# A Mamba block and an eight-expert feed-forward: starting, ending and the tail of the last expert done in smaller pieces

## The chip, the cores and the metric

One core of a Trainium2 chip runs the whole kernel. The metric is device time in microseconds (us). All arithmetic is float32, apart from small counting products in bfloat16.

## The reference

The input x is 2 sequences of 2048 tokens with 256 channels. Two stages follow each other, each closed by a residual and a layer norm.

```python
xn = (x - mu) * rsqrt(var + 1e-5) * norm_w + norm_b
xi, z = split(xn @ in_proj_w.T)                # 512 channels each
xc = silu(causal_conv4(xi) + conv_b)
dt, B, C = split(xc @ x_proj_w.T)              # 1, 16, 16 columns
delta = softplus(dt * dt_w + dt_b)
h[t] = exp(delta * A) * h[t-1] + delta * B * xc    # 512 channels x 16 states
y = (sum_n h * C + xc * D_skip) * silu(z)
x = layernorm(2 * x + y @ out_proj_w.T)
gates = softmax(x @ router_w + router_b)       # 8 experts, top 2, 640 slots each
x = layernorm(x + sum_e gate_e * (gelu(x @ w1_e + b1_e) @ w2_e + b2_e))
```

A token that finds its expert full gets nothing from it.

## The kernel before

The 4096 tokens are cut into 8 sections (`NSEC`) of 512. A section has 64 steps (`STEPS`): one for each of 16 states `n` and each of 4 channel groups `g` of 128. In a step `make_u` (L942) transposes the 4 tiles of `uT` into one of two PSUM banks, VectorE scans along time (`scan`, L1214), GpSimd multiplies two steps' `h` with the broadcast row of C (`make_ch`, L568), and TensorE adds the product, transposed back, to four PSUM banks (`add_y`, L951). ScalarE makes the decays (L674, up to 6 steps ahead) and `uT` (L684), of which GpSimd makes one tile in eight (L556).

What is left of the work is spread over these steps by a table written out by hand: `PLAN` for sections 0 to 6 and `LAST_PLAN` for section 7. Within section c the next section f = c+1 is prepared (`xi`, `conv`, `xp`, `dt`, `z`, `dxT`), section b = c-1 is finished (`ygT`, `out`, `residual`, `x1`), and section r = c-2 is routed and its rows are scattered to expert slots in memory (`choose`, `count`, `place`, `dispatch`). All of these products use two shared PSUM banks in turn, in the order of `unit_order`: a unit can start once the unit two places before it has been read out (`open_bank`). For `dt`, the first row of `bt` (of `xc @ x_proj_w`) is spread to 128 partitions by a product with a row of ones (L1004). ScalarE (`soft_abs`, L766) and VectorE (`keep_relu`, L1234) both read this bank, four times each, and the bank is free after the last of VectorE's. The unit two places behind it is the first `z` product (L1017).

Before section 0 a prologue prepares section 0 and normalises section 1, stage by stage over all groups. GpSimd's first transfer writes the empty pattern over all 5.2 MB of expert slots. After section 7 an epilogue finishes section 7: gate, `ygT` (L1032), `out` (L1041), statistics, `x1` (L718), `x1T`, `rt` (L1059), `choose` to `dispatch` (L597). Then the experts run one after the other, each with an up projection (L1188), gelu (L919) and a down projection (L1199); each tile of 128 results gets its bias and gate (L1443, L1446) and is added by an indirect transfer with accumulation to `y_rows` in memory (L655). The last pass waits for all of these, reads `y_rows` back in 8 pieces, normalises them (VectorE statistics, GpSimd power, ScalarE L925) and writes the output.

## Time before, and how its profile is read

The median of 3 runs is 1380.57 us (1378.71 to 1382.34). The profiled execution took 1385.24 us, of which 1383.4 us is the span of its instructions.

| stage | from, us | to, us | length, us |
|---|---|---|---|
| prologue, to the first scan | 0 | 85.5 | 85.5 |
| section 0 | 85.5 | 195.9 | 110.4 |
| sections 1 to 6 | 195.9 | 903.8 | 707.9 |
| section 7 | 903.8 | 1004.8 | 101.0 |
| epilogue, to the first up projection | 1004.8 | 1060.4 | 55.6 |
| eight experts | 1060.4 | 1351.5 | 291.1 |
| last scatter and final pass | 1351.5 | 1383.4 | 31.9 |

The stages follow each other, so their lengths add up to the span. The granted clock of TensorE is 1.00 at 2.4 GHz and 0.50 at 1.2 GHz. Before about 36 us the profile holds no record of the clock and prints 1.00, although products of 512 columns there last twice as long as later ones.

### The profile page before, as it was taken

The page shows a single profiled execution, that of the slowest core. Times are in us where ns is not written, and L with a number is a line of the kernel's source. Part 1 is how long each engine was busy: PE and PEld are TensorE (multiplying, and loading weights), DVE is VectorE, ACT ScalarE, POOL GpSimd, SP SyncE. Part 2 cuts the span into 40 slices and gives each one's busy share as a digit, 9 for nine tenths or more (in the row PEclk, how much of TensorE's full clock was granted, in tenths as well). Part 3 has the DMA queues.
Part 4 walks back from the last instruction along what each step waited for, and adds up shares of the span by engine and source line. Part 5 has one row for each costly group of instructions (what it writes and reads, how often), then busy time and mean ns, then how long its engine had stood idle before and what let it go on. Part 6 is the DMA issues. An engine that isn't in the chain of part 4 may idle for free. (4 is left out here: it accounts for less than half of the span.)

```text
span 1383.4 us, 19205 instructions
## 1 busy us (share of the span) xinstructions
PE 1188.9 (86%) x6960; PEld 915.5 (66%) x6960; DVE 873.3 (63%) x1221; ACT 915.8 (66%) x1567; POOL 869.3 (63%) x554
## 2 busy tenths in 40 slices
PE   1778899989989988998998899788764999999990
PEld 0356677757757866775776687587652777777770
DVE  1358788788988889888788888998820111111114
ACT  1579889889979988898898898888621111111114
POOL 1148597677798889779878978989932222212123
PEclk9999899999999999999999999999976999999995
DMA  8100021002113110311301211132102322333318
GB/s 233 62 31 33 31 77 47 32 31 78 46 55 85 47 51 36 92 38 44 92 31 46 72 39 41 44 140 93 39 23 75 71 80 61 83 95 91 92 18 253
DMA packets 61278, 94.30 MB, mean 68 GB/s; under 512 B 9376, under 2 KB 48053, under 8 KB 61056
## 3 DMA queue, kind: packets, MB, share of 16 engines
q1 hardware_dynamic: 50912, 78.60, 17.4%
q0 software_dynamic: 10272, 14.47, 5.1%
q8 instruction: 56, 0.92, 0.3%
q14 instruction: 38, 0.31, 0.1%
HBM read 70.98 MB, written 27.63 MB: 71 GB/s over the span
## 5 line engine op out<-in xcount | busy, mean ns | idle before, releaser
L568 POOL TENSOR_TENSOR ch<-h,c_bc 128x1024 f32<-128x1024 f32 x256 | 606.7, 2382 | 121.8 <-DVE h L1214 115.5
L1214 DVE TENSOR_TENSOR_SCAN h<-decay,carry,banks 128x512 f32<-128x512 f32 x384 | 479.5, 1269 | 75.2 <-PE banks L942 58.3
L674 ACT ACTIVATE decay<-delta,nega 128x512 f32<-128x512 f32 x512 | 360.6, 714 | 65.4 <-DVE h L1214 62.2
L942 PEld LDWEIGHTS banks<-ident,uT 128*128 128x128 f32 x2048 | 245.3, 144 | 206.1 <-issue 121.3
L942 PE MATMUL banks<-ident,uT 128*128 128x128 f32 x2048 | 323.9, 283 | 50.4 <-DVE h L1214 24.1
L951 PE MATMUL banks<-ident,ch 128*128 128x128 f32 x2048 | 309.8, 277 | 5.2 <-POOL ch L568 5.1
L951 PEld LDWEIGHTS banks<-ident,ch 128*128 128x128 f32 x2048 | 245.4, 144 | 6.1 <-POOL ch L568 6.1
L655 POOL DMA_INDIRECT y_rows<-eo_w,gidx x40 | 61.8, 1544 | 240.8 <-DVE eo_w L1446 235.5
L919 ACT ACTIVATE hid<-banks,b_sb 128x640 f32<-128x640 f32 x64 | 50.8, 794 | 245.1 <-PE banks L1188 245.1
L1214 DVE TENSOR_TENSOR_SCAN h<-decay,banks 128x512 f32<-128x512 f32 x128 | 152.5, 1210 | 44.2 <-PE banks L942 37.8
L684 ACT ACTIVATE uT<-dxT_odd,bcT 128x512 f32<-128x512 f32 x224 | 152.9, 710 | 0.0
L684 ACT ACTIVATE uT<-dxT_even,bcT 128x512 f32<-128x512 f32 x224 | 152.7, 710 | 0.0
L1443 DVE TENSOR_TENSOR eo<-banks,b_bc 128x256 f32<-128x256 f32 x40 | 17.0, 425 | 128.1 <-PE banks L1199 128.1
L1017 PE MATMUL banks<-in_sb,xnT 128*128 128x512 f32 x128 | 73.1, 673 | 26.3 <-DVE delta L1234 26.1
L987 PE MATMUL banks<-xi,conv_diag 128*128 128x512 f32 x192 | 95.3, 593 | 0.0
L546 POOL TENSOR_TENSOR xi<-delta,xc 128x512 f32<-128x512 f32 x32 | 46.0, 1448 | 63.3 <-DVE delta L1242 63.3
L976 PE MATMUL banks<-xnT,in_sb 128*128 128x512 f32 x128 | 65.9, 625 | 19.2 <-ACT xnT L723 19.2
L597 POOL DMA_INDIRECT slot_rows<-rows,slot x64 | 64.2, 1002 | 19.7 <-issue 13.1
L1188 PE MATMUL banks<-xgT,w_even 128*128 128x320 f32 x256 | 72.1, 441 | 1.0 <-DVE xgT L1431 1.0
L1199 PE MATMUL banks<-w_odd,hid 128*128 128x256 f32 x320 | 70.1, 380 | 1.9 <-ACT hid L919 1.9
L1199 PE MATMUL banks<-w_even,hid 128*128 128x256 f32 x320 | 70.1, 380 | 1.4 <-ACT hid L919 1.4
L1188 PE MATMUL banks<-xgT,w_odd 128*128 128x320 f32 x256 | 70.1, 432 | 0.0
(140 smaller groups left out, 1343.1 us busy)
## 6 DMA issues: line engine op xcount, KB each, us to landing
c_bc<-c_rows SPq DMA_DIRECT2D x64, 512.0 KB, 3.7
w_even<-in_w_dram SPq DMA_DIRECT2D x8, 1024.0 KB, 9.1
w_odd<-in_w_dram SPq DMA_DIRECT2D x8, 1024.0 KB, 7.9
slot_rows<-rows POOLq DMA_DIRECT2D x1, 5160.0 KB, 25.9
xg<-slot_rows SPq DMA_DIRECT2D x8, 645.0 KB, 4.5
x_in<-in_x_dram SPq DMA_DIRECT2D x8, 512.0 KB, 6.5
xb<-in_x_dram SPq DMA_DIRECT2D x8, 512.0 KB, 7.9
y_rows<-rows SPq DMA_DIRECT2D x8, 512.0 KB, 6.5
```

What stands on the lines that cost most here:

```text
L568: pool.tensor_tensor(ch[:, j % RC, :, :], h[:, k % RH:k % RH + 2, :], c_bc[:, q % RB, n % 2:n % 2 + 1, :].to_broadcast([P, 2, SEC]), ALU.m ...
L597: pool.indirect_dma_start(slot_rows[:, :], bass.IndirectOffsetOnAxis(ap=slot[:, i, k:k + 1], axis=0), rows[:, i, k, :], None, bounds_check ...
L674: act.activation(decay[:, k % RD, :], delta[:, c % 2, g, :], ACT.Exp, scale=nega[:, n % NST, g:g + 1]).then_inc(decay_done, 1)
L684: act.activation(uT[:, n % 2, i, :], dxT[c % 2][:, i, :], ACT.Copy, scale=bcT[:, c % 2, i, 1 + n % NST:2 + n % NST]).then_inc(uT_act, 1)
L942: mm = pe.transpose(u_ps[k % 2][:, tcol(i)], uT[:, n % 2, i, g * P:(g + 1) * P], ident[:, :])
L951: mm = pe.matmul(y_ps[i][:, g * P:(g + 1) * P], ch[:, j % RC, k % 2, tcol(i)], ident[:, :], is_transpose=True, start=False, stop=(k % STEP ...
L976: mm = pe.matmul(bank, in_sb[:, k, g * P:(g + 1) * P], xnT[:, k, :], start=(k == 0), stop=(k == KD - 1))
L987: mm = pe.matmul(bank, conv_diag[:, g, j, :], xi[:, g, j:j + SEC], start=(j == 0), stop=(j == HALO - 1))
L1017: mm = pe.matmul(bank, xnT[:, k, tcol(i)], in_sb[:, k, DI:], start=(k == 0), stop=(k == KD - 1))
L1188: mm = pe.matmul(banks[:, 2 * (m % 2) + a, 0:HALF], w1_sb[e % 2][:, kd, m * P:(m + 1) * P], xgT[:, e % 2, kd, a * HALF:(a + 1) * HALF], st ...
L1199: mm = pe.matmul(banks[:, 4 + (ST * e + t) % 2, 0:DIM], hid[:, m, t * P:(t + 1) * P], w2_sb[e % 2][:, m, :], start=(m == 0), stop=(m == HG ...
L1214: dve.tensor_tensor_scan(h[:, k % RH, :], decay[:, k % RD, :], u_ps[k % 2], start, ALU.mult, ALU.add).then_inc(scans, 1)
```

## The change

- Prologue. The clearing of the expert slots moves from the start to step 20 of section 0. The input projection's weights are loaded by ScalarE's queue, the small parameters get semaphores of their own, and the statistics of section 1 come before the convolution. Forty transposes of the identity run on TensorE at the start (`keep_warm`). Channel groups are taken in the order 2, 3, 0, 1: the convolution of groups 2 and 3 is done by VectorE, that of 0 and 1 by TensorE. The dt row goes to two banks that the recurrence does not use yet, and the first `dxT` goes to the four banks of y, from where ScalarE makes the first `uT` directly. Only 2 of the 6 first decays come before it.
- dt's row. In sections 1 to 7 it is no longer spread by a product. `spread_dt` on the SyncE queue stores it to memory and loads it back broadcast to all partitions, into `soft[:, 3]`. `keep_relu` goes; ScalarE writes `dt * dt_w + dt_b` to `delta` instead (`soft_input`) and `make_delta` takes its maximum with 0.
- Half banks. Products of `xi`, `conv`, `xp` and `z` with 512 columns become two of 256, and `out` is issued one product at a time, so that the plan can place smaller pieces. `PLAN` and `LAST_PLAN` are new.
- Buffers. `ch` has 6 places for pairs of steps and not 4; the broadcast C rows have 2 and not 4, each good for 8 steps.
- Section 7. ScalarE makes all of `uT`. The last two steps' products with C are made by VectorE, one by one.
- Epilogue. Gate, transposes, projection, statistics, scale and `x1` go tile by tile, with banks of their own; `x1T` and the routing go by halves of the section. `x1` is made by VectorE. After the last count, 130 transposes of the identity run on TensorE. The first expert's rows are loaded in two parts by two queues and transposed into two pairs of banks.
- Final pass. It starts once the first 7 experts' results have landed and writes all rows while expert 7 is computed. The tokens of expert 7 are then redone: GpSimd gathers their rows of `y_rows`, VectorE adds the expert's weighted result, takes the statistics and normalises tile by tile, and GpSimd scatters the rows over the output, once the whole of it has been written.

```diff
-RC = 4
-RB = 4
+RC = 6
+RB = 2
...
-def by_pool(n):
-    return (n + 1) // 2
+def pool_makes(n):
+
+    return n % 2 == 1 and n // NST != LAST
...
+            def spread_dt(f):
+
+                sp.dma_start(dt_rows[f:f + 1, :], bt[0:1, :]).then_inc(dt_stored, 16)
+                store_c(f)
+                sp.wait_ge(dt_stored, 16 * f)
+                sp.dma_start(soft[:, DG - 1, 0:SEC], dt_rows[f, :].partition_broadcast(P)).then_inc(dt_in, 16)
...
-                for j in range(4):
-                    load_c(8 * c + RB + j)
...
+                for j in range(STEPS // 8):
+                    if c < LAST and 8 * j <= PLAN["take_xp"][0] < 8 * (j + 1):
+                        wait_emptied(sp, "xp", f)
+                        spread_dt(f)
+                    if 8 * c + RB + j < ALL // 8:
+                        load_c(8 * c + RB + j)
...
-            sp.wait_ge(added, 16 * ST * EXPERTS + 16)
+            sp.wait_ge(added, 16 * ST * LATE + 16)
...
+                    if c == 0 and k == 20:
+                        clear_slots()
...
+            def late_rows(t):
+
+                pool.wait_ge(lo_done, t + 1)
+                pool.indirect_dma_start(
+                    out[:, :], bass.IndirectOffsetOnAxis(ap=gidx[:, LATE % 2, t:t + 1], axis=0),
+                    lo[:, t, :], None, bounds_check=TOK - 1, oob_is_err=False).then_inc(late_out, 16)
...
+            for s in range(FT + 2):
+                all_rstd(s)
+            late_rstd(0)
+            all_rstd(6)
+            late_rstd(1)
+            all_rstd(7)
+            late_rstd(2)
+            late_rstd(3)
+            pool.wait_ge(out_stored, 16 * (NT // FT))
+            late_rows(0)
+            late_rows(1)
+            late_rstd(4)
+            for t in range(2, ST):
+                late_rows(t)
...
+            def soft_input(f, g):
+                act.activation(delta[:, f % 2, g, :], dt_row(f), ACT.Identity, bias=dtb_sb[:, g:g + 1],
+                               scale=dtw_sb[:, g:g + 1]).then_inc(input_done, 1)
...
+            def keep_warm(bank, times):
+
+                for _ in range(times):
+                    pe.transpose(bank[:, 0:P], ident[:, :], ident[:, :])
...
-            def project_z(f, i, k):
-                bank = bank_of("z", f, i)
-                if k == 0:
+            def project_z(f, i, piece):
+                bank, h, k = bank_of("z", f, i), piece // KD, piece % KD
+                if piece == 0:
                     open_bank("z", f, i)
-                mm = pe.matmul(bank, xnT[:, k, tcol(i)], in_sb[:, k, DI:], start=(k == 0), stop=(k == KD - 1))
-                if k == KD - 1:
+                mm = pe.matmul(bank[:, half_of(h)], xnT[:, k, tcol(i)], in_sb[:, k, DI + h * HALF_SEC:DI + (h + 1) * HALF_SEC],
+                               start=(piece == 0), stop=(k == KD - 1), skip_group_check=True)
+                if piece == 2 * KD - 1:
                     mm.then_inc(filled, 1)
...
-            def keep_relu(f, g):
-
-                dve.wait_ge(abs_done, DG * (f + 1))
-                mm = dve.tensor_scalar(delta[:, f % 2, g, :], bank_of("dt", f), dtw_sb[:, g:g + 1],
-                                       minus_dtb[:, g:g + 1], ALU.mult, ALU.max)
```

## Rows read from the trace of the kernel before

**Rows 1.** Windows by stage: busy us (instructions) of five engines, clock, DMA

```profile
0.00:85.50 85.50, 41.11 (x108) 19.75 (x109) 20.38 (x53) 34.18 (x60) 12.13 (x26) 0.93 0.41 120
...
313.90:432.70 118.80, 109.14 (x717) 83.38 (x716) 103.34 (x130) 106.20 (x189) 98.60 (x60) 0.99 0.18 59
903.80:1004.80 101.00, 85.15 (x657) 76.20 (x656) 88.28 (x129) 80.56 (x130) 93.13 (x60) 0.97 0.27 92
1004.80:1060.40 55.60, 22.45 (x105) 18.68 (x104) 11.01 (x44) 8.53 (x14) 20.25 (x24) 0.63 0.18 61
1060.40:1351.50 291.10, 287.79 (x1222) 226.98 (x1222) 42.93 (x98) 50.84 (x64) 60.22 (x39) 0.99 0.29 71
1351.50:1383.40 31.90, 0.00 (x0) 0.00 (x0) 14.22 (x74) 15.82 (x32) 11.64 (x17) 0.54 0.86 271
```

**Rows 2.** Timeline to the first scan: start, duration, work, idle before

```profile
8.35 2.07 ACT L710 ACTIVATE x_in<-x_in,shift,rstd 128x256 f32<-128x256 f32 x4 [0.66 <-POOL shift L535]
...
28.93 0.26 ACT L801 ACTIVATE aexp<-alog_sb 128x64 f32<-128x64 f32 x1 [18.41 <-DMA dtb_sb<-in_dt_b_dram]
...
31.05 9.90 PE L976 MATMUL banks<-xnT,in_sb 128*128 128x512 f32 x16 [18.55 <-ACT xnT L723]
...
40.78 10.47 PE L987 MATMUL banks<-xi,conv_diag 128*128 128x512 f32 x24
...
56.63 0.59 ACT L756 ACTIVATE bt<-banks 33x512 f32<-33x512 f32 x1 [2.53 <-PE banks L996]
...
65.23 6.30 POOL L546 TENSOR_TENSOR xi<-delta,xc 128x512 f32<-128x512 f32 x4 [56.92 <-DVE delta L1242]
...
73.99 0.60 ACT L779 ACTIVATE dxT_even<-banks 128x512 f32<-128x512 f32 x1 [2.85 <-PE banks L1025]
...
76.83 2.54 ACT L684 ACTIVATE uT<-dxT_even,bcT 128x512 f32<-128x512 f32 x4
...
85.54 2.33 DVE L1214 TENSOR_TENSOR_SCAN h<-decay,banks 128x512 f32<-128x512 f32 x2 [9.70 <-PE banks L942]
```

**Rows 3.** Windows of the recurrence line alone, steps 40 to 47, section 2

```profile
386.60:393.60 7.00, 5.01 (x4) 1.00 0.24 72
393.60:405.70 12.10, 5.10 (x4) 0.86 0.11 38
```

**Rows 4.** Waits, 100 to 965 us: total, times, longest

```profile
PEld banks L1017 <- DVE delta L1234: 22.2, 7, 3.7
```

**Rows 5.** DMA issues, whole run: count, KB each, median us to landing

```profile
c_bc<-c_rows SPq DMA_DIRECT2D x64, 512.0 KB, 3.7
...
slot_rows<-rows POOLq DMA_DIRECT2D x1, 5160.0 KB, 25.9
...
slot_rows<-rows,slot POOLq DMA_INDIRECT x64, 2.3
```

**Rows 6.** Groups on GpSimd in section 7: busy us, mean ns

```profile
L597 POOL DMA_INDIRECT slot_rows<-rows,slot x9 | 9.1, 1008 | 2.6 <-issue 1.6 <-POOL rows L587 0.9
L556 POOL TENSOR_TENSOR uT<-dxT_odd,bcT 128x512 f32<-128x512 f32 x8 | 8.3, 1039 | 0.0
```

**Rows 7.** Chain that ended last, between the last scan and the experts

```profile
1009.79 1.98 PE banks L951 x8
...
1016.38 7.05 PE banks L1041 x32
...
1031.68 3.56 PE banks L1059 x16
...
1051.18 4.57 DMA xg<-slot_rows
```

**Rows 8.** Windows: two stretches in a row in section 7

```profile
975.40:978.70 3.30, 3.30 (x18) 3.30 (x16) 2.56 (x2) 2.48 (x4) 3.30 (x2) 0.50 0.02 5
978.80:983.40 4.60, 4.33 (x35) 3.61 (x34) 4.37 (x4) 4.20 (x7) 4.60 (x3) 1.00 0.00 0
```

**Rows 9.** Timeline of the final pass, ScalarE's part

```profile
1364.25 15.82 ACT L925 ACTIVATE yo<-yt,nmr,frstd 128x256 f32<-128x256 f32 x32 [30.35 <-DVE nmr L1452]
```

More of the change, by code:

```diff
@@ L42 @@
 RH = 8
[L43 to L44 removed]
+RC = 6
+RB = 2
 LAG = 6
+HALF_SEC = SEC // 2
 LAST = NSEC - 1
+LATE = EXPERTS - 1
 PLAN = {
[L51 to L61 removed]
@@ L110, in unit_order @@
                 order += [("rt", b) for j in due(c, k, "rt_b")] + [("cnt", b) for j in due(c, k, "cnt_b")]
-    order += [("ygT", LAST, i) for i in range(QT)] + [("out", LAST, i) for i in range(QT)]
-    order += [("x1T", LAST, k) for k in range(KD)] + [("rt", LAST), ("cnt", LAST)]
+    order += [("rt", LAST), ("cnt", LAST)]
     return order
@@ L879, in _ @@
                             take_xp(f)
+                        for j in due(c, k, "input"):
+                            soft_input(f, j)
                         for j in due(c, k, "abs"):
@@ new lines, in last_route @@
+            def last_route(half):
+                bank = bank_of("rt", LAST)
+                if half == 0:
+                    open_bank("rt", LAST)
+                pe.wait_ge(last_x1T_taken, half + 1)
+                for i in (2 * half, 2 * half + 1):
+                    for k in range(KD):
+                        mm = pe.matmul(bank[:, i * EXPERTS:(i + 1) * EXPERTS], x1T[:, k, tcol(i)], rw_sb[:, k, :],
+                                       start=(k == 0), stop=(k == KD - 1))
+                if half == 1:
+                    mm.then_inc(filled, 1)
```

655 lines of the change are left out of this document (438 added, 217 removed).

## The prediction

> **What bounds the kernel now.** I read the windows by stage first [rows 1]. They show one long chain of stages. Only in the experts is TensorE full (287.8 of 291.1 us), and there the change touches no product. In a section of the steady part four engines are nearly full: TensorE 109.1, ScalarE 106.2, VectorE 103.3 and GpSimd 98.6 of 118.8 us; what is lost is lost by their waiting for each other. In section 7 GpSimd is first, with 93.1 of 101.0 us. In the prologue, the epilogue and the final pass no engine is half busy, save ScalarE just so in the last: these 85.5 + 55.6 + 31.9 = 173.0 us are latency. So I took the rest from views in order of time: the timeline of the prologue [rows 2], the recurrence within a section [rows 3], the waits [rows 4], the transfers [rows 5], and the chain after the last scan [rows 7].
>
> **The prologue, up to bt.** ScalarE stands for 18.4 us until 28.9 us for the last small parameter, and the scale of xn is behind that wait, so the projection begins at 31.05 [rows 2]. These small transfers share the engines with the clearing of the slots, 5.2 MB that take 25.9 us [rows 5]. The change takes the clearing away and waits for norm_w and norm_b alone. x is normalised at 10.4 us [rows 2]; with two transposes and two copies more, the projection can begin at about 12.4. Its 8 products take 9.9 us now; at the convolution's rate (10.47 us for 12 products, 0.87 each) [rows 2] 7.0 us, so to 19.4. The convolution by TensorE is halved to 6 products, 5.2 us, the other half lying beside it on VectorE (8 operations of some 0.7 us); with copies and a wait for section 1's normalisation in ScalarE's queue I put its end at 24.8, the last silu at 26.3, after a table load and the exponential of A the copy to bt's end at 28.9. Today it ends at 57.2 [rows 2]. Gain 28.3 us.
>
> **From bt to the first scan.** Today that takes 85.5 - 57.2 = 28.3 us. Softplus on ScalarE stays as it is. What goes: the z products that stand ahead of dxT (dx ends at 71.5, the first dxT is copied at 74.0: 2.4 us), the copy of dxT before uT (74.0 to 76.8: 2.9 us), and the normalisation and transposes of section 1 between the end of uT at 79.4 and its transposes at about 84.4 (5.0 us) [rows 2]. Together 10.3 us, so the first scan starts at 28.9 + 18.0 = 47, and the prologue saves **38.5 us**. Its bounds: if VectorE's share of the convolution or the small loads are late, they can give back 15 us (half of the 31 us before the projection today); nothing can give more than some 3 us beyond the sum.
>
> **Section 0.** Four decays and the copies of xn (about 3 us on ScalarE) now come after the first uT, and the clearing starts at step 20, beside loads that have 8 steps to land. Against that stands what every section gains (below). Net **1 us**.
>
> **Sections 1 to 6.** The recurrence takes 7.0 us for steps 40 to 43 and 12.1 us for the next four [rows 3]: about 5 us lie there. The waits name the cause: TensorE's z product stands 22.2 us in 7 times for L1234 [rows 4], VectorE's four readings of the dt bank, and make_u is queued behind it in TensorE's order. The change removes the bank's unit, the four readings (some 3 us of VectorE) and the product of ones (1.1 us of TensorE). It adds four activations at 0.64 us, as the four of uT [rows 2], 2.5 us on ScalarE, just where softplus already makes it late. Next to be late is therefore ScalarE: 106.2 + 2.5 = 108.7 us is a floor near which a section won't come. Smaller pieces cost next to nothing: the 32 instructions of out, with 256 columns, take 7.05 us [rows 7], so two halves of one product (4 instructions) 0.88 us against 0.87; for 32 products a section 0.3 us. Bounds of the gain for each section: nothing, if ScalarE's burst takes the place of VectorE's; 8.8 us, if it comes to 110. I take 4.5 of the 5.1 us, since smaller pieces and a longer ch ring also help elsewhere: 6 x 4.5 = **27 us**. This is the least certain term.
>
> **The detour by memory.** A broadcast load of C lands in 3.7 us [rows 5]; the store of 2 KB ahead of it I put between 1.8 and the same 3.7: 5.5 to 7.4 us, three or four steps of 1.84 us. The plan leaves six (take_xp at 40, the first input at 46); ScalarE runs ahead by one or two, and a load of C can stand before it on SyncE's queue. Covered, I say, at nothing; uncovered it costs up to 4 us a section, with decays and uT queued behind it on ScalarE.
>
> **The ring of C rows.** Two places of 8 steps: a load is issued when the place is free, and has 14.7 us to land against 3.7 [rows 5]. Nothing.
>
> **Section 7.** GpSimd's 8 uT go to ScalarE, 8.3 us of the engine that is full [rows 6]; ScalarE has room (80.6 of 101.0). VectorE at 88.3 and TensorE at 85.2 [rows 1] are next, so not all of it comes out: **6 us**, between 3 and 8.
>
> **The epilogue.** Counted from the last scan's end at 1004.8. VectorE makes the last two products in 1.5 us, so the last add_y ends at +2.1; now it is at +7.0 (1011.8). Gate and transposes of the first tile and its copy end at +4.1; the 32 instructions of out then take 7.05 us [rows 7], to +11.2. Statistics, rstd and x1 of the last tile follow in 2.6 us, to +13.8; half of the x1T and rt work remains behind that, 2.5 us where rt alone now takes 3.56 [rows 7]: +16.3. Today rt ends at 1035.2, +30.4. From there to the landing of the slots nothing changes (15.9 us, to +32.2). The first expert's load takes 4.57 us [rows 7]; cut in two, about 4.0; its transposes into separate banks and the two copies side by side take 2.3 us for the 4.7 of today. Up projection at +38.5 where it was at +55.6: 17.1 us. It also starts at 2.4 GHz if the warming works; today the granted clock is 0.63 over the epilogue and 0.99 over the experts [rows 1], so expert 0 begins at 1.2 GHz, worth some 2 us, of which I take half. **18 us**, between 8 and 20.
>
> **The final pass.** Today the end lies 31.9 us behind the last down product [rows 1]. Of this ScalarE's 32 normalisations are 15.8 us [rows 9]. The change puts them, in ScalarE's order, right behind expert 7's last gelu, where the down products begin, whose 80 instructions take 17.6 us at 0.22 each. So they end 1.8 us before the last product does. The last piece of the output lands 3.3 us after them (today 1380.1 to 1383.4) [rows 1, 9], 1.5 us behind that product. From here GpSimd is the path: two scatters at 1.3 us (1.0 and 0.3 of issue) [rows 6], one power with its addition (put at as much), three scatters (3.9), and of the landing of 2.3 us [rows 5] the 1.3 behind the issue: 1.5 + 2.6 + 1.3 + 3.9 + 1.3 = 10.6 us. The last tile's own path (bias, sum, statistics, power) is over before its turn. That would be 21.3 us; since every piece of yo has to follow closely I take **20 us**, between 15 and 22.
>
> **Sum.** 38.5 + 1 + 27 + 6 + 18 + 20 = 110.5 us. Against the profiled execution that gives 1385.2 - 110.5 = 1274.7, against the median of the runs, 4.7 us lower, 1270.1. I say 1272.
>
> **Rivals.** *ScalarE takes over (8%).* For: it is at 106.2 already, gets 2.5 more in four steps. Against: VectorE and TensorE are freed there. The sections keep their length: 1272 + 28 = 1300. *The detour isn't covered (8%).* 4 us x 7 sections: 1300. *The sections gain more (15%).* The new plan's small pieces take out the other peaks as well, down to 110 us: 21 + 3 us more, 1248. *The prologue is late (10%).* 15 us given back: 1287.
>
> *The warming stays slow (5%).* 130 transposes at half speed (0.22 us; 8 take 1.98 with the end of the last [rows 7]) take 28.6 us where 17 are there until the first expert's rows land: some 11 us late, 1283. The trace speaks against it: in a stretch of section 7 with nothing but transposes on TensorE the granted clock is 0.50 [rows 8], it is 1.00 in the stretch right behind it, and no other product came between. The Trainium skill (TensorE: Matmul & The Clock Gate, Part 4: PE-mode transpose) says that a transpose doesn't count as activity for the clock; by it the gain of the clock wouldn't come either. Here the trace disagrees, since the clock rose on transposes.
>
> *Slower (3%): C rows late.* The ring has two places, and each of 62 loads would hold GpSimd, then TensorE. To eat 110.5 us each has to be 1.8 us late, so to land in 16.5 us. The clearing, at 25.9 us, shows that a queue can be so slow, but all loads median 3.7 [rows 5]. *Nothing comes of it (2%)*: the stages that aren't full turn out bound elsewhere.
>
> **Chances and range.** The forecast has 49%, 1260 to 1284 by itself. A change within 0.3% (4 us) can't be told from none. The range 1250 to 1302 takes in ScalarE, the detour, the prologue and the warming, and leaves out half of the larger gain and the last two cases. Faster 95%, same 2%, slower 3%.
>
> **What would show it.** The first scan at 47 us; steps 44 to 47 of a section at 7 to 8 us, no wait of L1017's successor for VectorE, section lengths of 114 us (above 117: ScalarE or its wait for dt's row is the bound, and ScalarE's idle time before the new input tells which); section 7 at 95; 38 us from the last scan to the first up projection, with a granted clock of 1.00; expert stage unchanged at 291; the end 12 us behind the last down product. Wrong would be, above all, the 27 us of the sections.

## The result, and the profile after

The kernel after takes 1314.30 us, median of 4 runs (1313.63 to 1316.15), against 1380.66 for the kernel before on the same chip (4 runs): a ratio of 0.952, 95% interval 0.9505 to 0.9538. It is faster, as forecast, but by 66 us and not by 109; the time lies outside the range of 1250 to 1302. The profiled execution took 1316.15 us, its span 1313.7.

The windows by stage of the kernel after, cut where its stages meet: length, busy us (instructions) of TensorE, weight loads, VectorE, ScalarE, GpSimd, then clock, DMA share, GB/s.

```profile
0.00:50.60 50.60, 41.57 (x183) 32.27 (x184) 24.24 (x64) 28.09 (x48) 10.28 (x26) 0.90 0.28 83
50.60:159.10 108.50, 95.94 (x675) 84.45 (x673) 83.73 (x84) 103.03 (x181) 89.04 (x46) 0.95 0.30 88
159.10:273.00 113.90, 104.47 (x751) 92.29 (x750) 93.61 (x101) 107.05 (x189) 91.12 (x50) 0.99 0.15 50
273.00:391.90 118.90, 109.29 (x780) 98.20 (x779) 103.03 (x125) 108.72 (x192) 98.73 (x61) 0.96 0.19 61
869.10:967.40 98.30, 84.07 (x660) 74.02 (x657) 88.19 (x129) 85.22 (x138) 84.02 (x50) 0.98 0.34 105
967.40:1011.20 43.80, 35.41 (x237) 32.05 (x235) 14.05 (x49) 7.40 (x17) 18.36 (x23) 0.84 0.15 42
1011.20:1300.50 289.30, 285.98 (x1222) 225.87 (x1222) 60.50 (x184) 66.49 (x96) 73.07 (x65) 1.00 0.38 106
1300.50:1313.70 13.20, 0.00 (x0) 0.00 (x0) 2.20 (x6) 0.00 (x0) 6.11 (x7) 0.62 0.18 63
```

Beside the same stages of before [rows 1], and beside the terms of the sum:

| stage | before | after | gain | forecast |
|---|---|---|---|---|
| prologue | 85.5 | 50.6 | 34.9 | 38.5 |
| section 0 | 110.4 | 108.5 | 1.9 | 1 |
| sections 1 to 6 | 707.9 | 710.0 | -2.1 | 27 |
| section 7 | 101.0 | 98.3 | 2.7 | 6 |
| epilogue and experts | 346.7 | 333.1 | 13.6 | 18 |
| final pass | 31.9 | 13.2 | 18.7 | 20 |
| sum | 1383.4 | 1313.7 | 69.7 | 110.5 |

Of the 40.8 us that are missing, 29.1 are in sections 1 to 6. There the reader sees a section 2 of 118.9 us where it had 118.8, with ScalarE at 108.72 us instead of 106.20, 2.5 us more, as costed. Yet section 1 is short, 113.9 us where it had 118.0, and it is the only one of the six in which no rows are dispatched.

The windows of the recurrence line alone, four steps each from step 40 of section 2, say where the time sits; those of before first, which go on where [rows 3] end.

```profile
405.80:414.40 8.60, 4.98 (x4) 1.00 0.20 61
414.40:421.20 6.80, 5.11 (x5) 1.00 0.11 39
```

The kernel after, steps 40 to 59:

```profile
346.30:351.00 4.70, 4.70 (x4) 1.00 0.37 137
351.00:357.20 6.20, 4.92 (x6) 1.00 0.28 74
357.20:367.70 10.50, 4.98 (x5) 0.87 0.17 63
367.70:379.40 11.70, 4.90 (x5) 0.79 0.06 23
379.40:386.00 6.60, 5.09 (x5) 0.80 0.22 82
```

Steps 44 to 47 fell from 12.1 to 6.2 us: the wait for the dt bank is gone, as forecast. Steps 40 to 43 fell too, from 7.0 to 4.7. But steps 48 to 55 rose from 15.4 to 22.2 us, and steps 36 to 39, by the starts of their scans, from 7.4 to 8.8. The gain came, and most of it was given back within the next eight steps.

The timeline of the kernel after in these steps: start, duration, work, and in brackets the idle time before it.

```profile
363.10 3.80 DVE L1460 SCALAR_TENSOR_TENSOR delta<-delta,xi 128x512 f32<-128x512 f32 x2
363.56 2.79 POOL L630 TENSOR_TENSOR ch<-h,c_bc 128x1024 f32<-128x1024 f32 x1
...
366.50 1.09 PE L1092 MATMUL banks<-ident,uT 128*128 128x128 f32 x4 [3.83 <-ACT uT L795]
...
368.88 0.67 DVE L1460 SCALAR_TENSOR_TENSOR delta<-delta,xi 128x512 f32<-128x512 f32 x1
369.46 1.27 DVE L1435 TENSOR_TENSOR_SCAN h<-decay,carry,banks 128x512 f32<-128x512 f32 x1
369.55 0.97 POOL L659 DMA_INDIRECT slot_rows<-rows,slot  x1 [0.30 <-issue]
...
370.54 2.51 POOL L605 TENSOR_TENSOR xi<-delta,xc 128x512 f32<-128x512 f32 x2
370.65 5.26 DVE L1460 SCALAR_TENSOR_TENSOR delta<-delta,xi 128x512 f32<-128x512 f32 x1
...
372.99 2.36 POOL L630 TENSOR_TENSOR ch<-h,c_bc 128x1024 f32<-128x1024 f32 x1
...
377.04 1.26 DVE L1435 TENSOR_TENSOR_SCAN h<-decay,carry,banks 128x512 f32<-128x512 f32 x1
```

Two things delay the scans. I call them A and B.

**A.** TensorE stands 3.83 us for `uT`: ScalarE is busy with the burst of `soft_input`, abs, exponential and logarithm, and `uT` is queued behind it. **B.** `make_delta` (L1460), an operation of VectorE with two operands in SBUF, takes 0.67 us at 368.88, and 5.26 us at 370.65, where GpSimd runs two `dx` and one `ch` without a pause. It ends 0.56 us behind that `ch` (375.91 against 375.35), so nearly the whole 5.26 us are waiting. The scan of step 54 is queued behind it on VectorE, and comes 7.6 us after the scan before. A smaller wait of the same kind lies ahead of step 52: of the two operations from 363.10 on the first takes 1.04 us and the second 2.83, and it ends 0.55 us behind the `ch` of 363.56.

The line of `make_delta` by itself in the kernel after: count, then minimum, median and maximum in ns.

```profile
L1460 DVE SCALAR_TENSOR_TENSOR delta<-delta,xi x28: 666/854/5557, 135.1 to 847.2; 128x512 f32<-128x512 f32 x28
```

The same line in the kernel before:

```profile
L1242 DVE SCALAR_TENSOR_TENSOR delta<-delta,dtb_sb,xi x32: 718/1664/2979, 64.4 to 880.9; 128x512 f32<-128x512 f32 x32
```

The reader sees that operations of this line were long already, up to 2979 ns for one of 718, and that its median was over twice its minimum. I hadn't looked at that. In section 1 of the kernel after, where no rows are dispatched, the four take 0.67 to 0.80 us; in each of sections 2 to 6 one takes 2.8 and one 5.1 to 5.6.

### The profile page after: what moved, and what is told of

The parts are those of the page before. It is cut to its first block and busy times, and to the rows that moved or that the text cites. A ratio compares the mean times of both kernels' runs of the same rounds, so it can differ in the third digit from the quotient of the medians.

```text
span 1313.7 us, 20540 instructions
## 1 busy us (share of the span) xinstructions
PE 1192.9 (91%) x7598; PEld 1030.6 (78%) x7598; DVE 876.5 (67%) x1224; ACT 937.4 (71%) x1599; POOL 865.7 (66%) x561
## 5 line engine op out<-in xcount | busy, mean ns | idle before, releaser
L1092 PE MATMUL banks<-ident,uT 128*128 128x128 f32 x2048 | 328.0, 285 | 83.9 <-DVE h L1435 39.6
L1092 PEld LDWEIGHTS banks<-ident,uT 128*128 128x128 f32 x2048 | 249.7, 146 | 139.7 <-DVE h L1435 67.1
L1103 PE MATMUL banks<-ident,ch 128*128 128x128 f32 x2048 | 315.3, 281 | 0.9 <-POOL ch L630 0.9
L1103 PEld LDWEIGHTS banks<-ident,ch 128*128 128x128 f32 x2048 | 250.4, 146 | 1.7 <-POOL ch L630 1.7
L1064 ACT ACTIVATE hid<-banks,b_sb 128x640 f32<-128x640 f32 x64 | 50.8, 793 | 221.0 <-PE banks L1409 221.0
L724 POOL DMA_INDIRECT y_rows<-eo_w,gidx x35 | 54.1, 1545 | 202.4 <-DVE eo_w L1719 197.0
L795 ACT ACTIVATE uT<-dxT_odd,bcT 128x512 f32<-128x512 f32 x232 | 158.5, 710 | 0.1
L1149 PE MATMUL banks<-xi,conv_diag 128*128 128x256 f32 x360 | 89.5, 379 | 0.0
L659 POOL DMA_INDIRECT slot_rows<-rows,slot x64 | 64.7, 1011 | 20.1 <-issue 11.8
L1420 PEld LDWEIGHTS banks<-w_odd,hid 128*128 128x128 f32 x320 | 60.5, 190 | 11.2 <-ACT hid L1064 3.1
L1420 PEld LDWEIGHTS banks<-w_even,hid 128*128 128x128 f32 x320 | 60.5, 190 | 10.4 <-ACT hid L1064 2.3
L1181 PE MATMUL banks<-in_sb,xnT 128*128 128x256 f32 x256 | 67.6, 393 | 0.0
```

The costliest lines, as they stand in the source:

```text
L659: pool.indirect_dma_start(slot_rows[:, :], bass.IndirectOffsetOnAxis(ap=slot[:, i, k:k + 1], axis=0), rows[:, i, k, :], None, bounds_check ...
L724: pool.indirect_dma_start(y_rows[:, :], bass.IndirectOffsetOnAxis(ap=gidx[:, e % 2, t:t + 1], axis=0), eo_w[:, e % 2, t, :], None, bounds_ ...
L795: act.activation(uT[:, n % 2, i, :], source, ACT.Copy, scale=bcT[:, c % 2, i, 1 + n % NST:2 + n % NST]).then_inc(uT_act, 1)
L1092: mm = pe.transpose(u_ps[k % 2][:, tcol(i)], uT[:, n % 2, i, g * P:(g + 1) * P], ident[:, :])
L1103: mm = pe.matmul(y_ps[i][:, g * P:(g + 1) * P], ch[:, j % RC, k % 2, tcol(i)], ident[:, :], is_transpose=True, start=False, stop=(k % STEP ...
L1149: mm = pe.matmul(bank[:, half_of(h)], conv_diag[:, g, j, :], xi[:, g, first:first + HALF_SEC], start=(piece == 0), stop=(j == HALO - 1), s ...
```

## Experiments on the sections

First scans and section lengths are read from the recurrence line of each profiled execution (us; steps of section 2):

| kernel | first scan | section 1 | sections 2 to 6, mean | steps 48-51 | 52-55 | 56-59 |
|---|---|---|---|---|---|---|
| before | 85.5 | 118.0 | 118.0 | 8.6 | 6.8 | 6.2 |
| after | 50.6 | 113.9 | 119.2 | 10.5 | 11.7 | 6.6 |
| e1, no input | 50.8 | 111.0 | 119.7 | 10.3 | 12.1 | 7.7 |
| e2, last dispatches later | 50.0 | 113.9 | 129.1 | 10.9 | 9.3 | 19.9 |
| e3, whole banks | 50.0 | 114.1 | 119.5 | 11.4 | 10.9 | 6.9 |
| e4, softplus on ScalarE | 50.0 | 109.6 | 113.8 | 7.3 | 8.0 | 9.7 |
| e5, dispatches earlier | 50.7 | 113.9 | 118.0 | 13.1 | 8.6 | 6.6 |
| e6, one operand | 50.1 | 113.9 | 117.8 | 10.9 | 10.5 | 6.7 |
| e9, before with e4's softplus | 82.0 | 112.9 | 115.3 | 8.0 | 6.6 | 7.4 |
| e10, burst kept | 50.4 | 114.1 | 116.4 | 10.4 | 9.3 | 5.7 |
| e11, e4 with e5's dispatches | 50.1 | 109.6 | 116.1 | 10.4 | 8.8 | 6.9 |
| e12, dx later | 50.7 | 118.6 | 121.9 | 10.5 | 10.6 | 12.3 |

The means of sections 2 to 6 repeat closely: e8 and e13 (below), which leave the sections as they are, have 119.1 and 119.2. Whole times of one kernel lie up to 7 us apart (e11, e13), so for kernels that were run once I read the sections and not the whole.

**e1: the four inputs left out (A taken away).** `make_delta` still reads two operands in SBUF, `soft` for both, so the input's value is left out.

```diff
-                        for j in due(c, k, "input"):
-                            soft_input(f, j)
...
-                dve.scalar_tensor_tensor(out=delta[:, f % 2, g, :], in0=delta[:, f % 2, g, :], scalar=0.0,
+                dve.scalar_tensor_tensor(out=delta[:, f % 2, g, :], in0=soft[:, g, 0:SEC], scalar=0.0,
```

> The changed kernel without its four soft_input activations in sections 1 to 7 (make_delta then takes soft for both operands, so the max(dt, 0) part of delta is left out). In the changed kernel TensorE waits up to 4.0 us a section for uT (L795), in five of sections 2 to 6. Theory A (ScalarE's burst of input, abs, exp and ln makes uT late): 4 x 0.8 = 3.2 us less in the burst, the wait for uT goes from 3.8 to about 1 us, sections 2 to 6 fall from 119.2 to about 116, the whole by some 15 us to 1299. Rival B (the wait of VectorE's make_delta for a gap in GpSimd's work is what sets the section): the delta operation of 5.2 us stays, the uT wait is swallowed by it, sections stay within 1 us and the whole within 5 us of 1314.

Measured: 1312.8 us in one run. Sections 0 and 1 are 3.0 and 2.9 us shorter, which is about the four activations of 0.80 us; sections 2 to 6 hardly move (119.7), and the delta operation still takes up to 5.6 us. So A costs 3 us where B is absent, and taking A away alone gives nothing where B is present. The trace shows why: in section 2 TensorE's stand for `uT` ahead of step 52 fell from 3.83 to 1.83 us, but there the second delta operation takes 2.86 us beside a `ch`, with a copy of z behind it, and the scan of step 52 (362.14) is queued behind both on VectorE. Steps 48 to 51 take 10.3 us for 10.5. The timeline of e1 there:

```profile
357.82 3.80 DVE L1459 SCALAR_TENSOR_TENSOR delta<-xi 128x512 f32<-128x512 f32 x2
358.26 2.81 POOL L630 TENSOR_TENSOR ch<-h,c_bc 128x1024 f32<-128x1024 f32 x1
...
359.21 0.63 PE L1090 MATMUL banks<-ident,uT 128*128 128x128 f32 x4 [1.83 <-ACT uT L795]
...
361.54 0.68 DVE L1487 COPY z_odd<-banks 128x512 f32<-128x512 f32 x1
362.14 1.27 DVE L1433 TENSOR_TENSOR_SCAN h<-decay,carry,banks 128x512 f32<-128x512 f32 x1
```

**e2: the last two dispatches after the deltas.**

```diff
-    "dispatch": [34, 36, 36, 40, 40, 43, 50, 50], ...
+    "dispatch": [34, 36, 36, 40, 40, 43, 57, 58], ...
```

> The changed kernel with the last two dispatches of a section at steps 57 and 58 instead of both at 50. Theory B (make_delta, with two operands in SBUF, runs only when GpSimd leaves a gap; the two dispatches and the dx products held up by them fill GpSimd just then; section 1, which has no dispatch, has no delta operation over 0.9 us and is 113.9 us long): the longest delta operation falls from 5.2 us to under 3, sections 2 to 6 fall from 119.2 towards 114 to 116, the whole by 15 to 25 us. Theory A (ScalarE's burst): the section stays within 1 us of 119.2, since ScalarE is unchanged.

Measured: 1362.46 us in one run. The longest delta operation fell to 2.84 us and steps 52 to 55 to 9.3, but steps 56 to 59 went to 19.9. The waits of e2 show why:

```profile
ACT rows L829 <- DMA slot_rows<-rows,slot: 53.5, 4, 13.8
```

ScalarE's `x1` rewrites the rows that the scatters read, so it stands up to 13.8 us for their landing, with decays and `uT` behind it. A new wait took the place of the old one, so the whole time says nothing about A against B. The part ahead of that wait does: with the long operation gone, steps 52 to 55 take what they take in e10, where `make_delta` is left out.

**e3: whole banks again.** The products of `xi`, `conv`, `xp` and `z` have 512 columns, each at the place of its second half.

```diff
-                mm = pe.matmul(bank[:, half_of(h)], xnT[:, k, tcol(i)], in_sb[:, k, DI + h * HALF_SEC:DI + (h + 1) * HALF_SEC],
-                               start=(piece == 0), stop=(k == KD - 1), skip_group_check=True)
+                mm = pe.matmul(bank, xnT[:, k, tcol(i)], in_sb[:, k, DI:], start=(k == 0), stop=(k == KD - 1))
```

> The changed kernel with its products of xi, conv, xp and z whole again (512 columns), each at the plan's place of its second half. The prediction put the halves at 0.3 us a section and a gain from smaller pieces within the 4.5. If small pieces matter for the recurrence, every peak section grows by 2 us or more (14 us in all, to 1328); if they cost more than they give, sections shrink by 0.5 to 1 us and the whole is 1307 to 1311. I expect it 5 us slower, 1319.

Measured: 1316.6 us in one run, sections 1 to 6 together 711.4 against 710.0. The half banks are worth next to nothing here (the expectation was 5 us slower), neither a gain nor the cause of the loss.

**e4: softplus by ScalarE alone (A's burst halved, B taken away).** In sections 1 to 7 delta is ln(1 + exp(dt w + b)), two activations for each channel group where there were four, and no `make_delta`.

```diff
             def soft_abs(f, g):
                 row = dt_row(f)
+                if f:
+                    act.activation(soft[:, g, 0:SEC], row, ACT.Exp, bias=dtb_sb[:, g:g + 1],
+                                   scale=dtw_sb[:, g:g + 1]).then_inc(abs_done, 1)
+                    return
...
+                    if part == 1:
+                        act.wait_ge(abs_done, DG * f + g + 1)
+                        act.activation(delta[:, f % 2, g, :], soft[:, g, 0:SEC], ACT.Ln, bias=1.0)\
+                            .then_inc(delta_done, 1)
```

> The changed kernel with delta in sections 1 to 7 as Ln(1 + Exp(dt * dt_w + dt_b)), made by ScalarE alone: 8 activations a section where there are 16, and no make_delta on VectorE. It takes away both suspected causes, the burst (about 6 us of ScalarE less) and the operation with two SBUF operands. If the two together hold the sections up, sections 2 to 6 fall from 119.2 to 110 to 112 us, the whole by 40 to 55 us to about 1265. If a third thing (TensorE's own work, GpSimd's backlog) is next in line, they stop at 115 and the whole at 1290.

Measured: 1277.94 us (1277.10 to 1279.77, 4 runs), ratio to before 0.926 (0.9243 to 0.928). Sections 2 to 6 are 113.8 us each, between the two cases of the expectation, and sections 1 to 6 together 678.4: 31.6 us less than in the kernel after, a little more than the 29.1 that were missing. The recurrence line of e4, steps 40 to 59 of section 2:

```profile
336.90:341.60 4.70, 4.67 (x4) 1.00 0.37 127
341.60:347.80 6.20, 4.92 (x6) 1.00 0.23 82
347.80:355.10 7.30, 5.00 (x4) 1.00 0.15 56
355.10:363.20 8.10, 4.85 (x5) 1.00 0.18 64
363.20:372.90 9.70, 4.99 (x6) 0.65 0.09 31
```

Steps 48 to 55 fell from 22.2 to 15.4 us, which is what they took before. Steps 56 to 59 rose from 6.6 to 9.7, so part of this gain was given back as well.

**e10: B taken away, A kept.** All four activations run; the logarithm writes delta itself.

```diff
+                    if f:
+                        if g == DG - 1:
+                            act.wait_ge(input_done, DG * f + DG)
+                        act.activation(delta[:, f % 2, g, :], soft[:, g, 0:SEC], ACT.Ln, bias=1.0)\
+                            .then_inc(delta_done, 1)
+                        return
...
             def make_delta(f, g):
+                if f:
+                    return
```

> The kernel after with make_delta left out in sections 1 to 7: ScalarE's logarithm writes delta itself, the abs, the exponential and the input are kept (the input's value, and with it the maximum of the input and zero, doesn't go into delta). Theory of two causes: ScalarE's burst (A) stays, VectorE's stretched operation (B) goes. Input left out (A gone, B there) gave 3 us in sections 0 and 1 and nothing in sections 2 to 6; both gone gave 5.5 in sections 2 to 6 (119.2 to 113.7). So here B alone should give what A does not: sections 2 to 6 from 119.2 to between 114 and 117, steps 48 to 51 still near 10, steps 52 to 55 from 11.7 to 8 or 9, and the time 1290 to 1305. Rival, that ScalarE's burst alone sets the length: steps 48 to 55 stay at 22 us, sections at 119, the time within 3 us of 1314.

Measured: 1303.56 us (1299.96 to 1304.81, 4 runs), ratio 0.944 (0.9407 to 0.9469). Sections 2 to 6 are 116.4 us, so B alone is worth 2.8; steps 48 to 51 stay at 10.4 and steps 52 to 55 fall to 9.3. The rival, that ScalarE's burst alone sets the length, would have left both. Ahead of step 52 A and B cover each other: here TensorE stands 4.08 us for `uT`, while in e1 VectorE's delta operation was last. In steps 52 to 55 taking B away helps (9.3 for 11.7), taking A away doesn't (12.1). From e10 on to e4, which takes eight of the burst's sixteen activations away, a section loses another 2.6 us (116.4 to 113.8).

**e6: make_delta with one operand.** It leaves out the maximum of the input and zero.

```diff
-                dve.scalar_tensor_tensor(out=delta[:, f % 2, g, :], in0=delta[:, f % 2, g, :], scalar=0.0,
-                                         in1=soft[:, g, 0:SEC], op0=ALU.max, op1=ALU.add).then_inc(delta_done, 1)
+                dve.tensor_scalar(delta[:, f % 2, g, :], soft[:, g, 0:SEC], 0.0, None, ALU.max).then_inc(delta_done, 1)
```

> The changed kernel with make_delta of sections 1 to 7 as one operation with a single SBUF operand, max(soft, 0); the max(dt, 0) part of delta is left out, ScalarE's burst stays. If two SBUF operands are what starves it, no delta operation is over 0.7 us and sections 2 to 6 lose 3 to 5 us (1289 to 1299 in all). If any VectorE operation from SBUF to SBUF of this kind waits for GpSimd, one of 3 to 5 us a section remains and the sections stay within 1 us.

Measured: 1307.95 us in one run, sections 2 to 6 at 117.8. The line in e6:

```profile
L1460 DVE TENSOR_SCALAR delta<-xi x28: 399/593/4673, 134.3 to 840.8; 128x512 f32<-128x512 f32 x28
```

Undisturbed the operation now takes 0.40 us, and it is still held up to 4.67 us. So a second operand isn't needed for the wait; this form, too, waits for GpSimd. The Trainium skill (SBUF — State Buffer, SBUF: two separate sides) says that VectorE and GpSimd share a pair of ports as an exclusive lock for a whole instruction, and that VectorE takes it for two SBUF inputs, against a GpSimd instruction that reads SBUF, or in a mode that uses two ports. That the two-operand form is held up, and the scans and the copies out of PSUM beside `ch` keep their 1.27 and 0.67 us, agrees with that; whether e6's form runs in such a mode no run shows. It also says that the one that comes second waits until the first is finished; the 5.26 us behind three GpSimd instructions in a row are longer than any one of them (2.36 us), so here the measurement decides: the second can wait through several.

**e12: dx moved away from make_delta.** One line of the plan, GpSimd's four `dx` two to five steps later.

```diff
-    ... "dx": [49, 50, 50, 52], ...
+    ... "dx": [54, 54, 55, 55], ...
```

> The kernel after with one line of the plan changed: GpSimd's four dx at steps 54, 54, 55, 55 instead of 49, 50, 50, 52, so that they no longer stand beside VectorE's make_delta at 51 to 53. Theory that VectorE's operation with two SBUF operands is held up as long as GpSimd runs without a pause: the longest delta operation in sections 2 to 6 falls from 5.3 to between 1 and 3 us (one pair of ch stays beside it), and a section becomes 1 to 4 us shorter, unless dx comes too late for dxT: 1294 to 1312. Rival, that the stretch comes from what ScalarE or the transfers do in these steps: it stays at 5 us, and the time at 1314 or above.

Measured: 1338.59 us (1336.9 to 1340.21, 4 runs), ratio 0.968 (0.9651 to 0.9717). The timeline of e12, VectorE's and GpSimd's lines:

```profile
378.80 3.15 DVE L1460 SCALAR_TENSOR_TENSOR delta<-delta,xi 128x512 f32<-128x512 f32 x1
379.01 2.39 POOL L630 TENSOR_TENSOR ch<-h,c_bc 128x1024 f32<-128x1024 f32 x1
...
383.07 0.66 DVE L1460 SCALAR_TENSOR_TENSOR delta<-delta,xi 128x512 f32<-128x512 f32 x1
```

The stretch followed GpSimd's work, as expected: with one `ch` beside it the operation takes 3.15 us and ends 0.55 us behind that `ch`; the longest of all is 3.5 where it was 5.6. The time went the other way. `dx` now comes so late that TensorE stands for it in front of the `dxT` transposes (17.5 us in 5 times between 159 and 860 us), and steps 56 to 59 take 12.3 us. What the expectation named as the exception decided the time.

**e5: the last dispatches earlier**, so that they don't stand between the ch pairs at steps 50 to 55.

```diff
-    "dispatch": [34, 36, 36, 40, 40, 43, 50, 50], ...
+    "dispatch": [34, 36, 36, 38, 40, 42, 44, 46], ...
```

> The changed kernel with the last four dispatches of a section at steps 40, 42, 44, 46 instead of 40, 43, 50, 50, so that GpSimd has them behind it when make_delta runs and x1 (step 54) need not wait for them. Theory B (make_delta starves behind GpSimd's products): the longest delta operation falls from 5.2 us to under 3, the section loses 2 to 5 us of its 119.2, the whole 1290 to 1304. Theory A (ScalarE's burst alone): 119.2 stays within 1 us. In the run with dispatches at 57 and 58 the longest delta operation was 2.8 us and steps 52 to 55 took 9.9 instead of 11.7 us, but ScalarE's x1 then waited 13 us for the rows to land.

Measured: 1309.91 us in one run; sections 2 to 6 at 118.0, steps 52 to 55 down by 3.1 and steps 48 to 51 up by 2.6. The expectation that the longest delta operation would fall under 3 us missed: it is now the first of a section's four that takes 5.9 to 6.1 us, in section 2 behind a `ch`, a `uT` and a `ch` without a pause, and the other three take 1.3 us or less. ScalarE also waits 5.7 us in 5 times for dt's row from memory, which it didn't in the kernel after. Here moving GpSimd's work about mainly moved the place where VectorE meets it.

**e9: the kernel before, with softplus on ScalarE alone.** No `keep_relu`, no `make_delta`, nothing else of the change.

```diff
-                act.activation(soft[:, g, 0:SEC], bank_of("dt", f), ACT.Abs, bias=dtb_sb[:, g:g + 1],
-                               scale=dtw_sb[:, g:g + 1]).then_inc(abs_done, 1)
+                act.activation(soft[:, g, 0:SEC], bank_of("dt", f), ACT.Exp, bias=dtb_sb[:, g:g + 1],
+                               scale=dtw_sb[:, g:g + 1]).then_inc(emptied_by("dt", f) if g == DG - 1 else abs_done, 1)
```

> The kernel before with nothing changed but softplus: delta is Ln(1 + Exp(dt * dt_w + dt_b)), made by ScalarE alone from the dt bank, 8 activations a section for 12, no keep_relu and no make_delta on VectorE. The dt bank is then free after ScalarE's fourth reading, with dt still spread by a product. If what the change gained in steps 44 to 47 (12.1 to 6.2 us) came of VectorE's readings leaving and not of the detour by memory, sections 1 to 6 fall from 118.0 to 112 to 114 us here too, the whole from 1380 to 1345 to 1355. If the bank itself is the trouble, TensorE's z product still waits for it, sections stay above 116 and the whole above 1365.

Measured: 1359.1 us (1358.81 to 1362.03, 4 runs), ratio 0.986 (0.984 to 0.9875). That is more than the 1345 to 1355 expected. Sections 1 to 6 fall from 707.9 to 689.7, and steps 44 to 47 of section 2 from 12.1 to 8.5, with the dt bank and its product of ones still there. So of the 29.5 us that separate e4's sections from those of before, softplus alone, put into the kernel before, brings 18. The other 11 go to the rest of the change (the detour by memory, the rings, the new plan, the half banks) on top of it; no run splits them, and e3 shows only that half banks bring nothing in the kernel after.

## Experiments at both ends

**e8: no identity transposes.**

```diff
-            keep_warm(u_ps[1], 40)
...
-            keep_warm(y_ps[QT - 1], 130)
```

> The changed kernel without both series of transposes of the identity (40 at the start, 130 before the experts). If they raise the clock: the first projections and the first 3.4 us of expert 0 run at 1.2 GHz, experts' stage 289.3 to 291.1 us as before the change, epilogue 1 to 1.5 us longer by slower transposes of the first rows, prologue 2 to 5 us longer; 1320 in all. If transposes don't count for the clock (the rule that my prediction weighed), nothing changes: 1314.

Measured: 1320.16 us in one run, span 1318.4. Windows of e8 from the last count on:

```profile
997.00:1013.00 16.00, 2.37 (x10) 1.99 (x10) 1.20 (x2) 0.15 (x1) 7.62 (x8) 0.50 0.25 69
1013.00:1019.00 6.00, 5.30 (x12) 3.56 (x13) 0.17 (x1) 1.23 (x2) 0.00 (x0) 0.58 0.64 249
```

The experts begin at 1.2 GHz. Their stage, from the first up projection at 1013.7 to the last down product's end at 1305.1, takes 291.4 us where the kernel after has 289.2 by the same count. So the second series is worth 2.2 us there, and 1.4 us between the last scan's end and the first up projection (45.1 for 43.7 us), where among others the transposes of the expert's first rows take 2.4 us instead of 1.3. At the start the first scan comes at 51.1 instead of 50.6, less than the 2 to 5 us expected.

The same place in the kernel after, before and after 996.4 us:

```profile
982.80:996.40 13.60, 10.15 (x50) 9.66 (x51) 3.51 (x26) 2.74 (x5) 2.93 (x7) 0.50 0.13 41
996.40:1011.20 14.80, 13.06 (x119) 12.64 (x117) 1.40 (x2) 0.70 (x1) 7.16 (x8) 1.00 0.26 68
```

From 991.26 on TensorE does nothing but identity transposes, and the granted clock goes from 0.50 to 1.00 at 996.4, before the first expert's rows are there. That settles the rival of the slow warming: against the rule named in the prediction, and as in [rows 8], transposes alone brought the clock up. The profile doesn't say whether these are transposes in the sense of that rule; it lists them as MATMUL.

**e13: 75 transposes ahead of the prologue instead of 40,** nothing else.

```diff
-            keep_warm(u_ps[1], 40)
+            keep_warm(u_ps[1], 75)
```

> The kernel after with 75 instead of 40 identity transposes ahead of the prologue. In the kernel after the granted clock is 0.50 from 13.4 to 20.2 us and the products of xi take 9.48 us (7.0 in my sum); in a run with 75 transposes beside other changes it stayed at 1.00 and they took 7.14 us, and the first scan came at 47.5. Theory that the clock alone makes the prologue late: first scan at 47.5 to 48.5, the products of xi at 7.1 us, every other stage as in the kernel after, the time 1311 to 1313. Rival, that the first scan came earlier there by the other changes: 50 or more, the time within 1 us of 1314.

Measured: 1314.77 us (1309.92 to 1316.23, 4 runs): no difference from the kernel after. TensorE's products in the prologue of the kernel after, `xi` and then `z`:

```profile
15.49 9.48 PE L1136 MATMUL banks<-xnT,in_sb 128*128 128x256 f32 x32 [0.96 <-ACT xnT L834]
...
36.66 8.86 PE L1181 MATMUL banks<-in_sb,xnT 128*128 128x256 f32 x32
```

The same in e13:

```profile
15.46 7.14 PE L1136 MATMUL banks<-xnT,in_sb 128*128 128x256 f32 x32 [1.26 <-ACT xnT L834]
...
35.08 10.17 PE L1181 MATMUL banks<-in_sb,xnT 128*128 128x256 f32 x32
```

The longer series kept the clock at 1.00 through the products of `xi`, and gave 2.3 us there; but the clock fell later instead (0.57 between 36 and 42 us, 0.72 in the kernel after), the products of `z` took 1.3 us more, and the first scan came at 50.4. The rival was right on the time, for another reason than it gave.

**e7 and e14: versions.** Both have e4's softplus and 75 transposes, so one and the same prologue. e7 also moves `x1` to steps 58, 58, 60, 61 and section 7's last count, place, gates and dispatches one to three steps earlier, with one more dispatch inside the section; e14 moves nothing. e11 is e4 with e5's dispatches.

> The softplus version (1277.9 us) with three edits, each in a stage of its own. x1 at steps 58, 58, 60, 61 instead of 54, 55, 59, 59: in sections 2 to 6 ScalarE waited 2.6 us there for dispatched rows to land; expected 113.7 to 111.5 us a section. 75 transposes instead of 40 at the start: TensorE's projection of xi took 9.5 us instead of 7.0 as the clock was down at 13.4 to 20.2 us; expected first scan 2 us earlier. In section 7 cnt_b, place_b, gates_b and the first dispatches 1 to 3 steps earlier: the first x1 of the epilogue waited until 979.4 for the scattered rows to land; expected 2 us less to the first up projection. Together 1277.9 - 11 - 2 - 2 = 1263; if GpSimd or TensorE is next in line in the sections, 1272.

> The kernel with softplus on ScalarE alone (1277.9 us), and the dispatches of a section's eight row groups at steps 34, 36, 36, 38, 40, 42, 44, 46, as in the run that took 4 us from the kernel after. There x1 waited 2.56 us for the landing of scattered rows in each of sections 2 to 6; with the last dispatch four steps earlier that wait is gone. If that wait is on the path: 1268 to 1275. If VectorE and GpSimd fill the place with other work, as when x1 was moved later (1279.8): 1276 to 1281.

> The kernel with softplus on ScalarE alone (1277.9 us), with 75 identity transposes for 40 and nothing else changed. In the run that had both and also moved x1 and section 7's dispatches, the last scan ended 2 us earlier, and the first up projection came 1.5 us later, since dispatches stood ahead of the last ch on GpSimd. So here both stay: 1275 to 1277. Rival, that the 2 us don't reach the end: 1278 to 1280.

Measured: e7 1279.75 us (1278.2 to 1280.46, 5 runs), ratio 0.927 (0.9255 to 0.9291); e11 1291.16 (1284.66 to 1291.67, 4 runs), ratio 0.933 (0.9291 to 0.9371); e14 1275.64 (1274.25 to 1276.76, 4 runs), ratio 0.924 (0.9213 to 0.926). In e7 the first scan came at 47.5, with a clock of 1.00 from start to end of the prologue; in e14 at 49.7, with 0.75 between 13.4 and 20.2 and 0.50 between 36 and 39. So with the clock up the first scan came 3.1 us earlier than in the kernel after (some 0.4 of it before the first product), but whether it stays up differs between executions of the same instructions. The later `x1` gave nothing: ScalarE's wait for the dispatched rows, 10.3 us in 5 times in e4, is gone in e7, and sections 2 to 6 still take 113.8 us where 111.5 was expected, so that wait wasn't on the path. What e7 gained in the prologue it lost after the last scan, where a dispatch at 926.62 stood in front of the last `ch` on GpSimd (927.66): the last scan ended 2.0 us earlier than in e4 and the first up projection came 1.5 us later. e11 shows that what helps with B there hurts without: earlier dispatches took 1.2 us from a section of the kernel after and added 2.3 to one of e4, against both cases of its expectation (TensorE's waits for GpSimd's `uT` are 19.9 us instead of 10.4, ScalarE's for dt's row 5.8 instead of 0.8; which of the two sets the length isn't shown). e14 and e4 can't be told apart by their intervals; they beat the kernel after by 36 and 39 us.

## Why the prediction was wrong in size and right in sign

**The step that failed: sections 1 to 6, 27 us.** Its first half held. The 22.2 us of L1017's wait [rows 4] named the cause of the 12.1 us [rows 3], and steps 44 to 47 went to 6.2 us, lower than the 7 to 8 forecast. What failed is "I take 4.5 of the 5.1 us". The text itself said that ScalarE is next to be late and that a burst taking the place of VectorE's would leave a gain of nothing, and then took nearly all. The rival of ScalarE at 8% had the right outcome, 1300 against 1314, and half of the mechanism: A is worth 3 us (e1, sections 0 and 1), close to the four activations, which take 0.80 us each and not the 0.64 of the sum. The other half no case named: `make_delta`, costed at nothing since it was already there, waits for GpSimd in sections 2 to 6 and holds the scans behind it, 2.8 us a section by e10. Ahead of step 52 each covers the other, which is why e1 alone gave nothing. In section 1, where B is absent, the gain is 4.1 us, close to the 4.5; in sections 2 to 6 a section is 1.2 us longer than before. This term makes 29.1 of the 40.8 us that are missing; with them the time would have been 1285, inside the range.

That `make_delta` was longer because it now meets more of GpSimd's work in a row is shown by the timelines of the kernel after and of e12, and by e2 and e5, where the longest changes its length or its place with GpSimd's work. Why the meeting is worse than before I can't give in full: the removed stall let GpSimd's `dx`, dispatches and `ch` and VectorE's deltas arrive in the same eight steps, and e5, e11 and e12 show that small shifts of either move the time both ways.

**Prologue, 38.5; measured 34.9.** The copy to bt ended at 34.3 us where the sum had 28.9: the products of `xi` began 3.1 us late and took 2.5 us more, at a clock of 0.50 between 13.4 and 20.2 us. Of the 3.1, 2.4 are x itself: VectorE's first statistics start at 7.74 us where they had 5.36. The input weights are now asked for at 0.85 instead of 1.29, beside x; that this is the reason no run shows. From bt on it was faster than thought, 16.3 us for 18.0.

**Section 7, 6; measured 2.7.** GpSimd fell from 93.1 to 84.0 us as computed, but no engine is above 90% in 98.3 us, so GpSimd's busy time isn't what bounds the section; what does, no run tested. The 6 was a share of busy time, read as path.

**Epilogue, 18; measured 13.6,** of it 11.8 to the first up projection and 1.8 in the experts, where the clock is 1.00 from the start (half of some 2 was taken). From the timeline of the kernel after:

```profile
976.20 3.62 PE L1342 MATMUL banks<-out_sb,ygT 128*128 128x256 f32 x16
...
979.38 0.55 DVE L1672 TENSOR_SCALAR rows<-xb,mv,rstd 128x512 f32<-128x512 f32 x1 [2.31 <-DMA slot_rows<-rows,slot]
...
983.57 1.85 PE L1363 MATMUL banks<-rw_sb,x1T 128*128 128x8 f32 x8 [1.71 <-ACT x1T L1039]
985.27 1.09 PE L1352 MATMUL banks<-ident,rows 128*128 128x128 f32 x4
...
987.05 1.87 PE L1363 MATMUL banks<-rw_sb,x1T 128*128 128x8 f32 x8 [0.69 <-ACT x1T L1039]
```

`rt` ends at 988.9, 21.5 us behind the last scan, not 16.3. The output products end 1.2 us late. VectorE stands for the landing of section 6's scatters before the first `x1`, and then makes all four one after the other, so the last ends 2.3 us late. Behind it the sum had 2.5 us and the trace has 5.4: the transposes of the second half are queued behind the first half's `rt`, at a clock of 0.50. From `rt` to the up projection it is 22.3 us, as forecast (22.2).

**Final pass, 20; measured 18.7.** By its path 13.2 us against 10.6. The timeline of the kernel after:

```profile
1302.37 1.13 POOL L746 DMA_INDIRECT out_dram<-lo,gidx  x1 [2.68 <-DMA out_dram<-yo]
...
1308.71 0.97 POOL L746 DMA_INDIRECT out_dram<-lo,gidx  x1 [0.31 <-issue]
```

The first scatter starts 1.9 us behind the last product (1.5 forecast); two scatters, a power and three scatters take 7.3 us where 7.8 were forecast. The end lies 4.0 us behind the last issue's end, not 1.3. The landing is as forecast: 2.4 us from the issue's start, so at 1311.1, 1.4 behind its end. What the sum left out is what comes after it, 2.6 us in which no engine computes and no transfer lands, up to the closing instructions of the queues.

**What held.** The detour by memory is covered: the store of dt's row is issued at 348.40, its load at 351.00 and lands in 3.2 us, the first input runs at 354.37 and ScalarE's wait for it isn't in the waits. There is little to spare: e5, whose plan differs by four dispatches, waits 5.7 us for it in 5 times. The ring of C rows has no wait either. Section 0 gained 1.9 us for 1.

## What to carry to other kernels

A stall that is removed from a loop with four nearly full engines uncovers what stood in its shadow; before crediting it, give the next late engine its bill, and take the lower bound where that bill is the size of the gain. Read an operation's minimum beside its median and maximum: the 718, 1664 and 2979 ns of `make_delta` were the sign, in the kernel before, that something held VectorE up inside it, and removing the operation was worth more than scheduling it. And replace work by less work first: two activations for four and an operation of VectorE brought 36 us, while the rearrangements of the plan (e2, e5, e12, and e7 and e11 on top of e4) moved the time from 4 us less, in a single run, to 48 us more.

## What the runs showed of the hardware

- A VectorE operation on SBUF of 0.67 us took up to 6.1 us (e5) beside GpSimd instructions issued back to back, and ended some 0.55 us after GpSimd's last; the reverse was small in these traces: the `ch` at 363.56, which began beside such an operation, took 2.79 instead of 2.36 us. An operation with one operand, 0.40 us, took up to 4.67 (e6). Scans, which read one operand from PSUM, kept 1.27 us beside the same `ch`.
- TensorE's granted clock rose from 0.50 to 1.00 at 996.4 us, when TensorE had done nothing but identity transposes since 991.26. In the prologue the same instructions ran at 1.00 throughout in one execution (e7) and at 0.50 and 0.75 in places in another (e14).
